# Rank-projection weights loaded ahead of x and summed on VectorE, in a layernorm, butterfly and gated-FFN kernel

## The edit

The load of `wbr_f` moves from ScalarE's queue, where it was the third, to SyncE's queue ahead of the first chunk of x. VectorE adds up the 16 blocks in one `tensor_reduce` into a new tile `wbr_s` (128x64 float32), TensorE multiplies that alone with ones, and VectorE subtracts the mean before its first cast; before, it did so after the cast of tile 1. The butterfly levels 0 to 7 come in pairs after the casts of tiles 1, 3, 5 and 7 instead of 0, 2, 4 and 6.

```diff
+    wbr_s = sbe("wbr_s", [128, 64], F32)
...
         @blk.sync
         def _(y):
+            y.dma_start(wbr_f[:, :], wbr_d[:, :]).then_inc(wbr_in, 16)
...
         @blk.tensor
         def _(t):
-            t.wait_ge(wbr_in, 16)
-            t.wait_ge(ones_set, 3)
-            for k in range(KC):
-                mm = t.matmul(small[:, 0:64], onesf[:, :], wbr_f[:, k * 64:(k + 1) * 64],
-                              start=(k == 0), stop=(k == KC - 1))
-            mm.then_inc(wmean_mm, 1)
+            t.wait_ge(wbr_sum, 1)
+            t.matmul(small[:, 0:64], onesf[:, :], wbr_s[:, :],
+                     start=True, stop=True).then_inc(wmean_mm, 1)
...
         @blk.scalar
...
-            s.dma_start(wbr_f[:, :], wbr_d[:, :]).then_inc(wbr_in, 16)
...
         @blk.vector
...
             v.drain().then_inc(ones_set, 2)
+            v.wait_ge(wbr_in, 16)
+            v.tensor_reduce(wbr_s[:, :], wbr_f[:, :].rearrange("p (k r) -> p r k", r=64),
+                            axis=mybir.AxisListType.X, op=ALU.add).then_inc(wbr_sum, 1)
+            v.wait_ge(wmean_mm, 1)
+            v.scalar_tensor_tensor(
+                wbr_c[:, :].rearrange("p (k r) -> p k r", r=128)[:, :, 0:64],
+                small[:, 0:64].unsqueeze(1).to_broadcast([128, KC, 64]), -1.0 / D,
+                wbr_f[:, :].rearrange("p (k r) -> p k r", r=64),
+                ALU.mult, ALU.add).then_inc(wbr_cent, 1)
...
             for k in range(KC):
                 v.wait_ge(x_in[k * NX // KC], 16)
                 v.tensor_copy(xlnk(k), xk(k)).then_inc(x_cast, 1)
-                if k in (0, 2, 4, 6):
-
+                if k in (1, 3, 5, 7):
                     v.wait_ge(af_in, 32)
+                    butterfly(k - 1)
                     butterfly(k)
-                    butterfly(k + 1)
-                if k == 1:
-
-                    v.wait_ge(wmean_mm, 1)
-                    v.scalar_tensor_tensor(
...
-                        ALU.mult, ALU.add).then_inc(wbr_cent, 1)
```

More of the change, by code:

```diff
@@ L130, in build_nc @@
     wmean_mm = sem("wmean_mm")
+    wbr_sum = sem("wbr_sum")
     wbr_cent = sem("wbr_cent")
@@ L617, in _ @@
                 v.tensor_copy(xlnk(k), xk(k)).then_inc(x_cast, 1)
-                if k in (0, 2, 4, 6):
+                if k in (1, 3, 5, 7):
                     v.wait_ge(af_in, 32)
+                    butterfly(k - 1)
                     butterfly(k)
-                    butterfly(k + 1)
-                if k == 1:
-                    v.wait_ge(wmean_mm, 1)
-                    v.scalar_tensor_tensor(
-                        wbr_c[:, :].rearrange("p (k r) -> p k r", r=128)[:, :, 0:64],
-                        small[:, 0:64].unsqueeze(1).to_broadcast([128, KC, 64]), -1.0 / D,
-                        wbr_f[:, :].rearrange("p (k r) -> p k r", r=64),
-                        ALU.mult, ALU.add).then_inc(wbr_cent, 1)
                 if k == 9:
```

## What the kernel has to compute

```python
x = L0_attn_u                                  # (1, 8192, 2048) float32
n = layernorm(x)                               # (x - mean) / sqrt(var + 1e-5)
state = n @ W_b_rank @ W_b_state               # 2048 -> 64 -> 256
for lvl in range(8):                           # butterfly on the 256 states
    state = apply A_factors[lvl] (2x2) along binary axis lvl
x = x + state @ W_c_rank @ W_c_model + D_vec * n   # 256 -> 64 -> 2048
n = layernorm(x)
g = n @ ((gate_w - 128) * gate_scale).T        # 2048 -> 8192
u = n @ ((up_w - 128) * up_scale).T
x = x + (silu(g) * u) @ ((down_w - 128) * down_scale).T
```

## The kernel as it stood

| | |
|---|---|
| time, median of three runs | 1290.89 us |
| the profiled execution's own time | 1290.51 us |
| its span on the slowest core (all cores 1285.1 to 1289.0) | 1289.0 us |
| TensorE busy | 1239.5 us (96%) |
| VectorE busy | 791.7 us (61%) |
| ScalarE busy | 658.9 us (51%) |
| TensorE's mean granted clock by core | 0.986 to 0.990 |
| DMA | 102.77 MB, mean 80 GB/s |

### One profiled run, no edit

The page is one execution under the profiler, slowest core; times in us unless marked ns, Lnnn a source line. Parts: engine busy times, 40 slices in busy tenths (PEclk is TensorE's granted clock), DMA queues, the critical chain, the costliest instruction groups (busy, mean ns, idle before and its releaser), DMA issues.

```text
span 1289.0 us, 17111 instructions; the slowest of 8 cores (1285.1 to 1289.0 us)
## 1 busy us (share of the span) xinstructions
PE 1239.5 (96%) x5690; PEld 562.1 (44%) x5690; DVE 791.7 (61%) x1271; ACT 658.9 (51%) x608; POOL 59.6 (5%) x74
## 2 busy tenths in 40 slices
PE   4798999999999999999999999999999999999995
PEld 3343444444444444444444444444444444444442
DVE  3779676775544676675544676675544676676542
ACT  2792544444565444444565444444565444444551
POOL 1000000000111000000111000000111000000111
PEclk9898999999999999999999999999999999999997
DMA  9261111111776111111766111111776111111654
GB/s 286 88 245 43 57 35 48 50 35 48 140 126 128 50 34 50 50 35 48 143 123 127 50 34 49 50 34 49 141 124 128 50 34 49 50 33 49 115 85 79
DMA packets 28404, 102.77 MB, mean 80 GB/s; under 512 B 3312, under 2 KB 3520, under 8 KB 28320
## 3 DMA queue, kind: packets, MB, share of 16 engines
q1 hardware_dynamic: 18304, 67.12, 16.8%
q0 software_dynamic: 9424, 33.90, 16.2%
q10 hardware_dynamic: 592, 0.67, 0.2%
HBM read 60.00 MB, written 41.94 MB: 79 GB/s over the span
## 4 chain that ended last, share of the span: by engine, by line
PE 95%; ACT 1%; DMA 1%; issue 1%; DVE 1%; POOL 0%; ACTq 0%; DVEq 0%; POOLq 0%
PE bank L434 13%; PE bank L475 13%; PE bank L469 13%; PE bank L456 13%; PE bank L446 13%; PE bank L460 13%; PE bank L451 13%; PE bank L402 1%; PE bank L406 1%; DMA wbr_f<-wbr_d 1%; PE bank L384 1%; PE bank L386 1%; PE bank L388 1%; PE bank L312 1%; PE bank L373 0%
## 5 line engine op out<-in xcount | busy, mean ns | idle before, releaser
L540 ACT ACTIVATE w<-raw,n 128x2048 f16<-128x2048 uint8 x188 | 366.1, 1998 | 21.7 <-DVE xh L688 21.7
L564 ACT COPY ts<-bank 128x512 f32<-128x512 f32 x94 | 55.1, 586 | 257.4 <-PE bank L434 255.4
L759 DVE TENSOR_TENSOR ts<-bank,ts 128x512 f32<-128x512 f32 x94 | 65.0, 692 | 183.5 <-PE bank L446 183.3
L434 PE MATMUL bank<-xh,w 128*128 128x512 f16 x496 | 118.8, 383 | 2.4 <-ACT sg_sb L549 2.4
L446 PE MATMUL bank<-xt,w 128*128 128x512 f16 x496 | 117.2, 379 | 0.0
L469 PE MATMUL bank<-xt,w 128*128 128x512 f16 x496 | 117.2, 379 | 0.0
L451 PE MATMUL bank<-xh,w 128*128 128x512 f16 x496 | 117.2, 379 | 0.0
L460 PE MATMUL bank<-xh,w 128*128 128x512 f16 x496 | 117.2, 379 | 0.0
L456 PE MATMUL bank<-xt,w 128*128 128x512 f16 x496 | 117.2, 379 | 0.0
L475 PE MATMUL bank<-xh,w 128*128 128x512 f16 x496 | 117.2, 379 | 0.0
L766 DVE TENSOR_TENSOR ts<-bank,ts 128x512 f32<-128x512 f32 x94 | 65.0, 692 | 42.0 <-PE bank L451 41.9
(11 more groups left out here) (116 smaller groups left out, 1636.5 us busy)
## 6 DMA issues: line engine op xcount, KB each, us to landing
raw<-w_d SPq DMA_DIRECT2D x96, 512.0 KB, 3.3
out_d<-ts POOLq DMA_DIRECT2D x64, 512.0 KB, 7.2
x_sb<-u_in SPq DMA_DIRECT2D x8, 1024.0 KB, 22.4
out_d<-x_sb SPq DMA_DIRECT2D x16, 512.0 KB, 2.7
wbr_f<-wbr_d ACTq DMA_DIRECT2D x1, 512.0 KB, 13.8
t3w<-wcm_d POOLq DMA_DIRECT2D x1, 256.0 KB, 8.9
q_sb<-wbs_d ACTq DMA_DIRECT2D x1, 64.0 KB, 10.0
wcr_sb<-wcr_d ACTq DMA_DIRECT2D x1, 64.0 KB, 13.8
```

Of the source, the lines that this page charges most:

```text
L434: mm = t.matmul(BA, wk(n, A11, k), mv(B11, k), start=(k == 0), stop=(k == NP - 1))
L540: s.activation(w_sb[(n + 2) % NW][:, b * WB:(b + 2) * WB], raw_sb[(n + 2) % NR][:, b * WB:(b + 2) * WB], AF.Identity, bias=n128[:, :]).the ...
L564: s.copy(ts(n, P1), BA).then_inc(p1_cp, 1)
L759: v.tensor_add(ts(n, U2), BB, ts(n, P1)).then_inc(u2_done, 1)
```

## Forecast, written ahead of the run

The prediction took the first layernorm loop to wait for the rank weights, then for x and ScalarE: start 15 us sooner, end near 43 instead of 49.7, 7 us gained, hence 1284 us, with 1279 to 1289 eight times in ten.

## Timing with the edit

The edit hardly moved the run time (-0.48%).

The kernel after the change takes 1284.73 us (median of five runs, 1283.43 to 1285.52) against 1290.89 us: ratio 0.9952, 95% interval 0.9936 to 0.9967, a gain of 6.2 us.

The account below looks back on a forecast made before the run.

Parts of the forecast that it names:

- step 4: Layernorm loop's end: x and ScalarE's 2.0 us a tile limit the gain; tile 8 at about 27, end near 43, 7 us.
- The late weights held up the loop: Start of the kernel: layernorm sums wait for centred rank weights, landing 13.8 us after issue; first sum matmul near 24.8.
- The fp32 passes are part of the price: TensorE before the loop: 32 fp32 matmul passes take 7.1 us; the change removes 30 of them.
- The loop starts near 9 us: Layernorm loop's start: weights land by about 5 us, then sum 1.2 us, one matmul about 0.9 us, centring; 15 us sooner.
- The rest of the kernel only moves forward: Stages after the layernorm loop: they run in the same order and move forward with its end, 7 us.
- The clock as the way to a slower kernel: TensorE in the loop: slow clock at 2.55 us a tile ends it at 52, kernel 1293 us; slower had chance 0.07.

## Review

### Why the prediction was right

The time was forecast at 1284 us and measured at 1284.73. The mechanism was right; that the number came so close is partly luck, since two terms were off in opposite directions (step 4). The cause of the gain: the layernorm's first loop starts about 12 us sooner, because the rank weights are loaded ahead of x, and this carries through as far as x itself allows. With the load moved ahead of x and nothing else changed, the kernel took 1284.75 us, the whole gain; with 1 MB more loaded ahead of tiles 8 to 15 of x, so that tile 8 was squared 3 to 4 us later, the kernel after took 1289.25 us, 2.3 us under the kernel before instead of 6.2, while the same delay in the kernel before left its time at 1291.55 against 1291.53 beside it.

Step by step:

1. *The late weights held up the loop.* Right. They landed at about 16 us before and at 4.8 on the slowest core after; the first sum matmul moved from 24.98 to 13.14 us (means over the cores).

2. *The fp32 passes are part of the price.* Only with the late load. With the column sum moved to VectorE and the load left late, the kernel took 1287.31 us, 4.4 less than before. With the load early and the sum put back on TensorE it took 1285.27 us, within the noise of the kernel after: TensorE does its 7.06 us of passes while x is still on its way. The parts are not additive: the load alone gained 6.9 us and the sum alone 4.4, and both together 6.2, each against the kernel before measured beside it.

3. *The loop starts near 9 us.* Too early by about 4 us, through one term. The first chunk of x was taken to land as before, at 7.2; half a megabyte ahead of it put it at 11.87, and the sums wait for its cast. The weights themselves were centred at 8.8 us, about as forecast: the new sum was put at the 1.2 us of the centring, which reads the same 1,024 elements a partition, and took 1.87, but that was hidden behind x. The late first chunk cost nothing, since the second came at 16.08 against 16.36 before, and tile 8 later still. In the kernel before, the weights had moved over the DMA engines at the same time as these chunks, from another queue, and the unchanged second chunk fits a change that only altered the order. The Trainium skill, "DMA: Bandwidth & Descriptors", section "Issuing engines are not separate DMA queues", says that DMAs of all issuing engines run on the same 16 DMA engines and interleave; this case's trace agrees: the half megabyte took 13.79 us to land from ScalarE's queue beside x and 3.6 us as the first of SyncE's. On the sum, the Trainium skill, "VectorE: DVE Perf Modes", section "The perf-mode tier table", lists `tensor_reduce` among the operations that have only their slowest mode. Whether that is why it took 1.87 us against 1.23 for the centring is not shown: the table has no row for the centring's operation, the sum's input was also read in strides of 64 elements, and no run parts the two.

4. *Not all of it reaches the end, because x and ScalarE take over at tile 8.* Right, and this was the step that made the number, with luck in its size. Tile 8 was put at about 27 us, a figure that was not worked out, and came at 28.89 on the slowest core, behind 1 MB of raw FFN weights that the forecast did not name. From there to the end of the last square the forecast put 16 us, eight tiles at a square and a conversion each; it took 14.95, as tile 15 has no conversion. The two misses nearly cancel: the end was forecast at 43 and came at 43.84. ScalarE waited 2.8 to 3.5 us for tile 8 on every core of the kernel after, and it takes 15.8 us from tile 8 to the statistics in both kernels. Of 11.8 us at the start of the loop 5.6 reach the statistics.

5. *The rest of the kernel only moves forward.* Right, as far as the traces tell: the first FFN matmul started 6.1 us sooner and the median time fell by 6.2. Half a microsecond of the 6.1 was gained behind the start of the statistics, and no run shows by what.

6. *The clock as the way to a slower kernel.* It did not come about. Two of the eight cores showed a beginning of it. On the slowest one, core 1, TensorE stood 2.68 us before its work on tile 8, then ran the next pairs in 0.85 us instead of 0.43 until about 34 us, at a mean granted clock of 0.61 between 29.8 and 34.2 us, so mostly at the lower of its two levels, 1.2 and 2.4 GHz:

```profile
29.89 0.40 PE L326 MATMUL bank<-ident,q_sb 64*128 64x64 f32 x2 [2.68 <-DVE xln L625]
...
31.11 1.06 PE L343 MATMUL bank<-xln,wbr_c 128*128 128x512 bf16 x2
31.97 1.06 PE L349 MATMUL bank<-xsq,onesb 128*128 128x512 bf16 x2
...
34.74 0.59 PE L340 MATMUL bank<-xln,onesb 128*128 128x512 bf16 x2
35.17 0.59 PE L343 MATMUL bank<-xln,wbr_c 128*128 128x512 bf16 x2
```

It caught up just before ScalarE finished. On six cores the pairs stayed at 0.43 us, at a granted clock of 1.00, after pauses of 1.9 to 3.2 us. When three of ScalarE's conversions were taken out of that stretch, the lower clock came on all eight cores and TensorE ended last on all of them, on three, the slowest among them, as late as ScalarE had before; the time stayed at 1284.42 us.

What stays open is what decides whether the clock falls in such a pause, and why tile 8 arrived about a microsecond later in the traces of three further runs with the load ahead of x (squared at 30.0 to 30.4 us in the mean of the cores) than in that of the kernel after (29.1); their times, 1284.4 to 1285.3 us, hardly show it. The trace of the kernel after is of its fastest execution, so this may be chance.

### What to carry to other kernels

Before adding up what a change removes from a chain, find the next thing that the chain will wait for, here the arrival of x at tile 8, and count only up to that; two ways of shortening the same wait don't add up. A small operand that everything waits for belongs ahead of the bulk load, and here the bulk as a whole lost nothing by it, because that operand had been sharing the DMA engines with it anyway: the second chunk of x came at 16.5 us in the mean before and after. To find out whether an arrival has slack, delay it in both kernels: the one that doesn't care was not bound by it. The next thing to try here follows from that, and no run shows it: load the 1 MB of raw FFN weights that stands ahead of tile 8 behind it, and convert them later to match.

### What was unexpected of the hardware

The first megabyte of x landed at 11.87 us with half a megabyte ahead of it, 4.6 us later than without (4.2 in the mean over the cores), and the second one at the same time (16.52 against 16.56 in the mean); from then on the squares of tiles 2, 4 and 6, each a chunk apart, started at 16.08, 19.21 and 22.31 us on the slowest core, 3.1 us from one to the next.

TensorE's clock did not follow the length of a pause alone. In the kernel after, a pause of 2.2 us on one core and of 2.7 us on another was followed by pairs of 0.85 us, while on a third the pairs stayed at 0.43 after 3.15 us. With ScalarE's conversions moved, pauses of 2.4 to 3.1 us were followed by the slower pairs on all eight cores, for about 4 us on five and 6.7 on three, and that difference decided on which cores ScalarE's shorter part was worth anything.
